# Second modulated layer with its weights scaled per sequence, its product and its transpose merged, and new instruction orders on all engines

## The diff under test

The weights of the second modulated layer are now made per sequence. POOL multiplies identity and gate weights by the demodulation factor of each sequence (`modulated_in`), PE multiplies that by the shared output weights (`modulated`), and DVE scales by the style on the way out of PSUM (`modulated_out`), which leaves a matrix of 128 x 136 per sequence in `wg`. Tokens and logits then come from one product of the attention output with `wg`; `att_style`, `out_product` and `z_out` are gone. The softmax reciprocals are copied to SBUF by ACT and `divide` reads the attention sums from PSUM. The layer's bias is added where the expert tiles are read (`tokens_in`) and, for the logits, in routing (`lbias`). Further: POOL adds the opposite products pairwise before DVE sums them, the subtraction of the maximum takes one DVE instruction per half instead of two, the exponent sums take one instead of two, and the last exponentials are computed over two slots. On PE the three style products stand first, before the filler products, of which there are fewer. The loop over stages is replaced on every engine by an order written out call by call. Some waits are added to fit the new orders; they are not all shown.

```diff
--- before.py
+++ after.py
-        attS = sb("attS", [P, GT])
+        rinvT = sb("rinvT", [P, GT])
         attT = sb("attT", [P, GT])
-        zT = sb("zT", [P, GT])
+        wg = sb("wg", [P, B, C + NE])
+        zbias = sb("zbias", [P, P])
+        lbias = sb("lbias", [P, NE])
...
+            def modulated_in(g):
+                gp.wait_ge(s_setup_done, 1)
+                gp.wait_ge(s_gate_sb, 1)
+                if g > 1:
+                    gp.wait_ge(s_wg_ps, g - 1)
+                scale = demod[:, 2, g * G:(g + 1) * G].unsqueeze(2).to_broadcast([P, G, C + NE])
+                gp.tensor_tensor(wg_in[g % 2][:, :, :], identg[:, :].unsqueeze(1).to_broadcast([P, G, C + NE]), scale,
+                                 ALU.mult).then_inc(s_wg_in, 1)
+
...
-                gp.tensor_tensor(qk8[:, :, :, :].rearrange("p k d h -> p (k d) h"), q, qo, ALU.mult).then_inc(s_qk8_sb, 1)
+                gp.tensor_tensor(qk8[:, :, :, :].rearrange("p k d h -> p (k d) h"), q, qo, ALU.mult).then_inc(s_qk8_all, 1)
+                gp.wait_ge(s_qk8_all, g + 1)
+                lo, hi = (qk8[:, :, i * D // 2:(i + 1) * D // 2, :].rearrange("p k d h -> p k (d h)") for i in range(2))
+                gp.tensor_tensor(qk4[:, :, :, :].rearrange("p k d h -> p k (d h)"), lo, hi, ALU.add).then_inc(s_qk8_sb, 1)
...
-            for s in range(NG + 5):
-                if 0 <= s - 1 < NG:
-                    opposite_products(s - 1)
-                    score_products(s - 1, 1)
-                if s - 4 == NG - 1:
-                    send(0, 0, 0)
-                    send(1, 1, 0)
-                if 0 <= s - 4 < NG:
-                    scatter(s - 4)
-                if 0 <= s - 1 < NG:
-                    last_value_products(s - 1)
-                if s < NG:
-                    gp.wait_ge(s_kext_sb, s + 1)
-                    score_products(s, 0)
-
-            send(2, 2, 0)
-            with gp.Fori(1, NS // 3) as i:
+            modulated_in(0); modulated_in(1); modulated_in(2); modulated_in(3); modulated_in(4)
+            score_products(0, 0); opposite_products(0); modulated_in(5); score_products(0, 1); score_products(1, 0)
+            score_products(1, 1); last_value_products(0); opposite_products(1); modulated_in(6); modulated_in(7)
+            score_products(2, 0); score_products(2, 1); opposite_products(2); last_value_products(1)
+            score_products(3, 0); score_products(3, 1); opposite_products(3); last_value_products(2); scatter(0)
+            score_products(4, 0); score_products(4, 1); opposite_products(4); last_value_products(3); scatter(1)
+            score_products(5, 0); score_products(5, 1); opposite_products(5); last_value_products(4)
+            score_products(6, 0); opposite_products(6); score_products(6, 1); last_value_products(5)
+            score_products(7, 0); opposite_products(7); last_value_products(6); score_products(7, 1); scatter(2)
+            scatter(3); scatter(4); last_value_products(7); scatter(5); scatter(6); send(0, 0, 0); send(1, 1, 0)
+            scatter(7); send(2, 2, 0); send(3, 0, 1); send(4, 1, 1); send(5, 2, 1); send(6, 0, 2); send(7, 1, 2)
+            send(8, 2, 2)
+            with gp.Fori(EARLY // 3, NS // 3) as i:
...
-            pe.wait_ge(s_consts, 1)
-            keep_busy(4)
             pe.wait_ge(s_caff_ld, 16)
             for j in range(3):
                 last = mm(ps_d[:, j * B:(j + 1) * B], affsT[:, j, :], condT[:, :], start=True, stop=True)
             last.then_inc(s_sty_ps, 1)
+            pe.wait_ge(s_consts, 1)
             pe.wait_ge(s_par_ld, 16)
-            keep_busy(2)
+            keep_busy(3)
+            pe.wait_ge(s_zbias, 1)
+            mm(ps_zl[:, 512 + 3 * B:512 + 3 * B + NE], zbias[:, :], gatew, start=True, stop=True)
             pe.wait_ge(s_sq_sb, 1)
             for j in range(3):
                 last = mm(ps_zl[:, 512 + j * B:512 + (j + 1) * B], sqT[:, j, :], styles2[:, j, :], start=True, stop=True)
             last.then_inc(s_dem_ps, 1)
 
+            def modulated(g):
+                pe.wait_ge(s_wg_in, g + 1)
+                if g:
+                    pe.wait_ge(s_wg_sb, g)
+                for k in range(G):
+                    last = mm(zl[:, k, 0:C + NE], matsT[:, 5, :], wg_in[g % 2][:, k, :], start=True, stop=True)
+                last.then_inc(s_wg_ps, 1)
...
-            def out_product(g):
+            def gate_and_tokens(g):
                 pe.wait_ge(s_attT_sb, g + 1)
-                mm(ps_d, matsT[:, 4, :], attT[:, :], start=True, stop=True).then_inc(s_z_ps, 1)
-
-            def gate_and_tokens(g):
-                pe.wait_ge(s_zT_sb, g + 1)
+                pe.wait_ge(s_rinvT_sb, g + 1)
                 if g:
                     pe.wait_ge(s_mine_sb, g)
+                    pe.wait_ge(s_base_sb, g + 1)
                 for k in range(G):
-                    last = mm(zl[:, k, 0:C + NE], zT[:, k * P:(k + 1) * P], identg[:, :], start=True, stop=True)
+                    last = mm(zl[:, k, 0:C + NE], attT[:, k * P:(k + 1) * P], wg[:, g * G + k, :], start=True, stop=True)
...
+            head_product(0); keep_busy(2, 512); modulated(0); keep_busy(1, 512); head_hidden(0); modulated(1)
+            head_out(0); modulated(2); tokens_x2(0); head_product(1); keys(0); modulated(3); tokens_keys(0)
+            head_hidden(1); modulated(4); head_out(1); score_sums(0, 0); tokens_x2(1); keys(1); score_tokens(0, 0)
+            head_product(2); tokens_keys(1); modulated(5); score_sums(0, 1); value_sums(0, 1); score_tokens(0, 1)
+            head_hidden(2); score_sums(1, 0); head_out(2); score_sums(1, 1); tokens_x2(2); keys(2); head_product(3)
+            value_sums(0, 0); score_tokens(1, 0); tokens_keys(2); value_sums(0, 2); score_tokens(1, 1)
+            head_hidden(3); modulated(6); value_sums(0, 3); head_out(3); modulated(7); score_sums(2, 0)
...
+            score_sums(6, 0); gate_and_tokens(4); tokens_x2(7); keys(7); score_tokens(6, 0); score_sums(6, 1)
+            tokens_keys(7); value_sums(5, 0); score_tokens(6, 1); value_sums(5, 3); value_sums(5, 1); ranks(4)
+            reciprocals(5); value_sums(5, 2); score_sums(7, 0); gate_and_tokens(5); value_sums(6, 0)
+            value_sums(6, 3); reciprocals(6); score_sums(7, 1); value_sums(6, 1); ranks(5); score_tokens(7, 0)
+            value_sums(6, 2); score_tokens(7, 1); gate_and_tokens(6); z_transpose(0, 0); ranks(6); up(0, 0)
+            z_transpose(0, 1); value_sums(7, 1); up(0, 1); z_transpose(0, 2); value_sums(7, 0); z_transpose(1, 0)
+            up(0, 2); reciprocals(7); value_sums(7, 3); value_sums(7, 2); down_next(0, 0); gate_and_tokens(7)
+            z_transpose(1, 1); down_next(0, 1); up(1, 0); ranks(7); up(1, 1); z_transpose(1, 2); z_transpose(2, 0)
+            up(1, 2); down_next(0, 2); up(2, 0); down_next(1, 0); z_transpose(2, 1); down_next(1, 1); up(2, 1)
+            down_next(1, 2); z_transpose(2, 2); up(2, 2); down_next(2, 0); down_next(2, 1); down_next(2, 2)
+            z_transpose(EARLY // 3, 0)
...
-            def exps2(g):
-                a_(ps_e[:, 2, :, :], ps_e[:, 2, :, :], ACT.Exp, scale=SCALE).then_inc(s_e2, 1)
+            def exps23(g):
+                act.wait_ge(s_sub_ps, 2 * g + 2)
+                act.wait_ge(s_e3, g + 1)
...
-            def att_style(g):
-                for k in range(G):
-                    act.wait_ge(s_av_ps[k], g + 1)
+            def reciprocals_in(g):
+                act.wait_ge(s_rinvT_ps, g + 1)
                 if g:
                     act.wait_ge(s_attT_sb, g)
-                affine4(attS, ps_av, of(styles, 2, g), 0.0).then_inc(s_attS_sb, 1)
-
-            def z_out(g):
-                act.wait_ge(s_z_ps, g + 1)
-                if g:
-                    act.wait_ge(s_zt_ps, g)
-                affine4(zT, ps_d, of(demod, 2, g), vec[:, 7:8]).then_inc(s_zT_sb, 1)
+                a_(rinvT[:, :], ps_d, ACT.Copy).then_inc(s_rinvT_sb, 1)
...
-                a_(zt[u][:, :], ps_z, ACT.Copy).then_inc(s_zt2_sb[u], 1)
+                a_(zt[u][:, :], ps_z, ACT.Identity, bias=vec[:, 7:8]).then_inc(s_zt2_sb[u], 1)
...
+            head_demod(0); head_mix(0); head_relu(0); head_style(1); x2_rows(0); keys_style(0); head_demod(1)
+            keys_out(0); head_mix(1); keys_extended(0); head_relu(1); diagonal(0); head_style(2); keys_style(1)
+            score_out(0, 0); x2_rows(1); keys_out(1); exps01(0); keys_extended(1); head_demod(2); score_out(0, 1)
+            head_mix(2); diagonal(1); head_relu(2); head_style(3); score_out(1, 0); exps3(0); exps23(0)
...
-                both = bass.AP(tensor=qk8, offset=half * 2 * D * HALF,
-                               ap=[[G * D * HALF, P], [D * HALF, 2], [0, 2], [1, HALF], [HALF, D]])
+                n = D // 2
+                both = bass.AP(tensor=qk4, offset=half * 2 * n * HALF,
+                               ap=[[G * n * HALF, P], [n * HALF, 2], [0, 2], [1, HALF], [HALF, n]])
...
-                for k in (2 * half, 2 * half + 1):
```

(110 more changed lines are left out.)

364 lines of the change are left out of this document (110 added, 254 removed).

## The computation

```python
def modulated_linear(x, s, aff_w, aff_b, w, b):
    style = s @ aff_w.T + aff_b
    w_mod = w[None, :, :] * style[:, None, :]
    demod = jax.lax.rsqrt(jnp.sum(w_mod * w_mod, axis=2) + EPS)
    w_mod = w_mod * demod[:, :, None]
    return jnp.einsum('bni,boi->bno', x, w_mod) + b

x = x + attn(cond(x))                       # modulated layer, shift mix, relu layer, decaying scan, out layer
kx = modulated_linear(x, s, k_aff_w, k_aff_b, k_w, k_b).reshape(B, N, H, D)
scores = einsum('bnhd,bnjd->bnhj', kx, kx) / sqrt(D)      # heads of one token against each other
out = einsum('bnhj,bnjd->bnhd', softmax(scores), kx).reshape(B, N, F)
z = modulated_linear(out, s, o_aff_w, o_aff_b, o_w, o_b)  # the second modulated layer
logits = z @ gate_w                                        # 8 experts, the best one per token
out = x + p_best * (gelu(z @ w1[e] + b1[e]) @ w2[e] + b2[e])
```

## Where the time went without the edit

| what | value |
|---|---|
| time, median of 3 runs | 297.39 us (295.88 to 297.87) |
| profiled execution, its own time | 295.57 us |
| its span | 293.8 us |
| PE matmul busy | 254.8 us (87%) |
| PE weight loads busy | 215.4 us (73%) |
| DVE busy | 210.7 us (72%) |
| ACT busy | 185.0 us (63%) |
| POOL busy | 167.3 us (57%) |
| PE filler products of 512 columns, in the first 40 us | 10.6 us |
| ACT `attS` (32 pieces) and `zT` (32 pieces) | 9.1 us and 11.9 us |
| DVE subtraction of the maxima (32 pieces) | 12.2 us |
| DVE exponent sums, one slot and three slots (8 each) | 4.7 us and 7.6 us |
| POOL product of 128x1792, of 128x256, one each | 3.45 us, 0.73 us |
| POOL issue of one of 32 row scatters | 0.98 us |
| mean granted TensorE clock | 0.968 of full speed |

### Its profile

The page is one execution under the profiler, slowest core; times in us unless marked ns, Lnnn a source line. Parts: engine busy times, 40 slices in busy tenths (PEclk is TensorE's granted clock), DMA queues, the critical chain, the costliest instruction groups (busy, mean ns, idle before and its releaser), DMA issues.

```text
span 293.8 us, 6386 instructions
## 1 busy us (share of the span) xinstructions
PE 254.8 (87%) x1813; PEld 215.4 (73%) x1814; DVE 210.7 (72%) x470; ACT 185.0 (63%) x509; POOL 167.3 (57%) x121
## 2 busy tenths in 40 slices
PE   4979789999999999999999887976839999999950
PEld 4623558778778787887788777965729999999940
DVE  1531497897997998989979989744844766767640
ACT  1648366686675776867746535577246888888820
POOL 4001829359089598596794985616662545544550
PEclk9999999999999999999999997998997999999995
DMA  6951010000100201301002023123453433434300
GB/s 176 395 214 36 2 37 0 8 31 0 38 0 3 108 2 40 90 0 72 3 0 74 1 48 98 45 64 101 148 161 82 98 95 90 107 100 104 82 11 0
DMA packets 17287, 20.31 MB, mean 69 GB/s; under 512 B 2854, under 2 KB 14186, under 8 KB 17008
## 3 DMA queue, kind: packets, MB, share of 16 engines
q1 hardware_dynamic: 14256, 13.32, 16.7%
q0 software_dynamic: 2784, 6.33, 6.0%
q10 hardware_dynamic: 224, 0.37, 0.4%
HBM read 12.49 MB, written 7.97 MB: 70 GB/s over the span
## 4 chain that ended last, share of the span: by engine, by line
PE 34%; POOL 26%; issue 18%; DVE 9%; ACT 5%; SPq 2%; DMA 2%; POOLq 1%; ACTq 1%; DVEq 0%
POOL qk L388 11%; POOL av L405 9%; PE ps_e L584 8%; PE bank L573 8%; PE bank L451 6%; POOL expert_rows L414 4%; PE bank L584 4%; PE ps_e L573 3%; PE bank L460 2%; DVE av L1026 2%; POOL qk L396 1%; ACT bank L698 1%; SPq L314 1%; PE ps_zl L555 1%; SPq L277 1%
## 5 line engine op out<-in xcount | busy, mean ns | idle before, releaser
L388 POOL TENSOR_TENSOR qk<-kext 128x1792 f32<-128x1792 f32 x16 | 55.3, 3454 | 24.4 <-ACT kext L761 24.4
L451 PE MATMUL bank<-identg,av 128*128 128x128 f32 x512 | 60.8, 275 | 4.1 <-POOL av L405 4.1
L451 PEld LDWEIGHTS bank<-identg,av 128*128 128x128 f32 x512 | 57.2, 143 | 9.6 <-POOL av L405 5.8
L421 POOL DMA_INDIRECT out_dram<-x2s,oid x39 | 38.3, 982 | 37.8 <-DVE x2s L1167 34.6
L405 POOL TENSOR_TENSOR av<-e,kext 128x2048 f32<-128x2048 f32 x8 | 34.6, 4321 | 37.5 <-ACT e L785 37.5
L1026 DVE TENSOR_TENSOR av<-ps_e,kext 128x2048 f32<-128x2048 f32 x24 | 54.7, 2282 | 0.2 <-ACT ps_e L779 0.2
L414 POOL DMA_INDIRECT expert_rows<-rows,pos x32 | 31.3, 979 | 18.6 <-DVE pos L1082 10.5
L584 PE MATMUL ps_e<-w2s,qk 128*128 x208 | 29.7, 287 | 5.1 <-ACT qk L839 5.1
L451 PEld LDWEIGHTS bank<-identg,qk 128*128 128x128 f32 x256 | 28.7, 143 | 6.7 <-issue 3.5
L573 PE MATMUL bank<-zt,w1t 128*128 128x128 f32 x208 | 28.9, 283 | 4.7 <-ACT zt L829 4.7
L451 PE MATMUL bank<-identg,qk 128*128 128x128 f32 x256 | 30.9, 274 | 1.3 <-POOL qk L388 1.1
(11 more groups left out here) (166 smaller groups left out, 492.8 us busy)
## 6 DMA issues: line engine op xcount, KB each, us to landing
rest<-expert_rows SPq DMA_DIRECT2D x39, 65.0 KB, 1.9
zin<-expert_rows SPq DMA_DIRECT2D x39, 64.0 KB
w1s<-in_w_dram SPq DMA_DIRECT2D x1, 2048.0 KB, 7.9
w2s<-in_w_dram SPq DMA_DIRECT2D x1, 2048.0 KB, 12.4
x_in<-in_xT_dram SPq DMA_DIRECT2D x7, 256.0 KB, 2.7
expert_rows<-tail SPq DMA_DIRECT2D x9, 129.0 KB, 3.3
out_dram<-x2s,oid POOLq DMA_INDIRECT x39
b2s<-in_b_dram SPq DMA_DIRECT2D x1, 512.0 KB, 13.2
```

The lines of the kernel that those rows point to most:

```text
L388: gp.tensor_tensor(dst, q, qo, ALU.mult).then_inc(s_qk_sb, 1)
L421: gp.indirect_dma_start(out_rows, bass.IndirectOffsetOnAxis(ap=oid[u][:, 0:1], axis=0), orow[u], None, bounds_check=T - 1, oob_is_err=Fals ...
L451: return mm(dst, src, ident, is_transpose=True, start=start, stop=stop)
```

## Expected

PE (115.1 of 120 us) and DVE (108.6) were taken to bound the steady groups, and PE the expert loop. 297.4 - 5 (steady work) - 7 (drain), start about 0, gave 285.4: predicted 285 us, 276 to 294.

## Timing with the edit

Change in run time: -5.2%.

The kernel took 281.06 us (280.36 to 281.92, 4 runs) against 296.63 us before on the same chips: a ratio of 0.948, 95% interval 0.942 to 0.954. The forecast was 285 us, 276 to 294. The profiled execution took 280.36 us, its span is 278.6 us. Ratios and intervals are formed from executions in the faster of the chip's two states alone, so a ratio can differ a little from the quotient of two medians.

The account below looks back on a forecast made before the run.

Parts of the forecast that it names:

- the terms of the instructions on PE, DVE and POOL: Steady part: PE loses about 5.8 us, DVE some 7 against about 2 added; POOL's scalings and sums about 1.2 and 0.5 each.
- The ACT term: ScalarE over the kernel: loses attS (9.1 us) and zT (11.9) for one copy a group of about 5.
- PE and DVE are full, so work taken off them comes off the time (-5 us): Steady sequence groups, 40 to 160 us: both full engines shed 5 to 6 us of work, counted as -5.
- the start moves by about 0: Kernel start, before the steady groups: the change was given about 0 us there.
- the drain gives back about 7 us, 4 of them by the shorter link: Drain, 160 to 220 us, PE idle 14.2: shorter attS, product and zT chain plus denser order return about 7 us.
- the other side, a late start by five scalings and late scatters (303 us): Start 6 us later, drain 5 longer, 5 gained between: near 303 us; any slower outcome got 0.07.

## Looking back

### Why the time came out as predicted, and where the reasons did not

**The main cause.** The 15.6 us (ratio 0.948, 0.942 to 0.954) come from the new orders and the merged output layer together, and from neither half of the change alone. With all the new arithmetic in the old orders the kernel took 307.0 us, with the old arithmetic in the new orders 298.7 us, against 281.1 us with both and 294.7 us for the kernel before on the chip of these two runs. In the steady stretch the new order keeps DVE and PE busy almost without open waits (period of a group, from scan to scan, 17.5 us instead of 19.8), and it does so only with the short output layer: with nothing changed in it but the old layer put back, VectorE waited 13.7 us for token rows and 5.9 us for the styled sums, the period was 18.8 us and the time 297.2 us. The new order also has a price. It runs the heads ahead, and the first division comes 13 to 14 us later, with the old layer, where no weights are made, as with the merged one. With the merged layer the eight divisions take 22.7 us less than before and pay for that; with the old layer in the new order they take 6 or 7 us less and do not.

**The time and range.** Forecast 285 us, 276 to 294; measured 281.1. The direction, the range and the terms of the instructions on PE, DVE and POOL held. The ACT term did not: it was put at 16 us less and was 10.6 (185.0 to 174.4 us). It left out the bias in the expert tiles' copies (3.6 us) and the exponentials over two slots (1.5 us).

**Step: PE and DVE are full, so work taken off them comes off the time (-5 us).** This step failed for the orders that it was read from. It took 115 us of matmul busy time in 120, and 109 of DVE, as a bound. With the lighter work in the old orders the period was 19.83 us against 19.80 before: what was taken off PE, DVE and ACT did not shorten it. The busy share hid this, since it hardly differs between a PE that does 830 products in 120 us (115.1 us busy) and one that does 919 (118.1). In the new order the step does hold, in part: one product more a group, about 1 us of PE, made the period 0.55 us longer and the kernel 4 us slower (285.1 us; 6 us slower when each is measured against the kernel before on its own chip); 0.95 us more of DVE a group made it 0.85 us longer and the kernel 4.4 us slower (285.4 us; 6 by the same measure). That the last value product came 5.4 us earlier, next to the forecast 5, is therefore luck: a figure met by another mechanism. Nor is it the whole of the shorter period: eight groups at 2.3 us less would be 18 us. The kernel after runs the heads ahead, so that the last scan comes 22 us earlier (129.2 instead of 151.3) while the first division comes at 67.6 us instead of 53.8, and it gives most of the scans' lead back before the last group.

**Step: the start moves by about 0.** Right for what it named. The first scan began at 17.96 us instead of 18.14, and POOL's first score products at 28.6 instead of 28.2 although five scalings of 1.09 us stand ahead of them: POOL had waited there 24.4 us for its first keys. The three style products placed first gained no more than this 0.2 us. What the step did not see is the first division, 13.8 us later by the new order.

**Step: the drain gives back about 7 us, 4 of them by the shorter link.** Right in kind, too small. From the last value product to the last positions the kernel before took 24.3 us and the kernel after 11.8, 12.5 us less, of which 2.7 were lost again before the end: 9.8 where 7 were forecast. The link from the last division to the first routing instruction alone fell from 8.5 to 2.7 us, 5.8 where 4 were forecast; 3.4 us fell ahead of the division and 3.1 behind the routing's start. The forecast summed the instructions of the link; it left out that they wait for their place on an engine that is busy with expert tiles. The old second product had its input at 195.6 us and started at 198.5, behind an early tile's products.

**Step: the other side, a late start by five scalings and late scatters (303 us).** Little of it happened. The scatters moved behind the last score products were late enough that PE stood idle 3.0 us for the rows of the first early tile, and TensorE's granted clock fell behind it. But PE took these rows at 169.1 us, against 175.6 before. Slower outcomes existed, but by another way: the new weights in the old orders held up the first groups by 10 us (the fourth scan at 82.3 us instead of 72.1). PE and DVE make them in turns there, and they must be done before the first reciprocals.

**What sets the old period.** The theory that it is the sum of DVE's work and its open waits fell. With the new arithmetic in the old orders, and the reciprocals moved so that the wait of 1.1 us at the division went away, the period fell by 0.23 us and the wait turned up at the next opposite sums. What fits is a round over four engines: exponentials, 4.3 us of value products on POOL, 3.7 us of transposes on PE, the relu layer's product queued behind them, score sums, division and subtraction, 19.8 us in all. The kernel after takes POOL's value products one group later, and POOL's wait for exponentials fell from 37.5 us to 1.3. That this one move opened the round is argued from the traces; no run moved it alone. Nor is it enough: with the old arithmetic in the new orders that wait was down to 7.0 us too, and the period was 19.0 us.

**What of the old layer costs 16 us in the new order.** PE's product is 4 to 6 us: with one spare product a group the kernel took 285.1 us instead of 281.1. ACT's two passes are 3 or 4 us, if anything: with 20 us of spare work on ACT the kernel took 284.1 us instead of 281.1, and the intervals overlap. The rest, by subtraction and if the parts add, is its length: from the value sums to the rows it changes the engine six times instead of three, each time to its place in an in-order queue. In the Trainium skill, "PSUM — Partial Sum Buffer", section "Engine vs sequencer instructions", says that the queues of ScalarE, VectorE and GpSimd are strictly first in, first out. The trace agrees: with the old layer DVE stood idle 4.1 us at one routing instruction whose tokens were not there, until 203.8 us. An addition on DVE whose product PE had finished at 201.1 us stood behind it and ran at 205.3. The old layer was not given an order made for it, so 16 us are its price in this order, not a price in general.

### What to carry to other kernels

A new instruction order and lighter work with a shorter chain can each be worth nothing and be worth 5% together. In this kernel the order that leaves the busiest engines hardly idle worked only with the short link, and lighter work did not pay in the old order, whose period it did not touch. An order that starts one stage later must win that back in the groups that follow. Before work is counted as time, measure the period of the loop and follow one round of waits through all engines, GpSimd too; a busy share of 96% on TensorE is no proof of a bound. To find out, put each half back alone, and add a spare instruction to each engine in turn.

### What the runs showed of the hardware beyond this

A bias that comes from memory makes a small instruction on ScalarE dearer. The expert tiles' copy of 128x128, before with `Copy`, and after with `Identity` and the layer's bias:

```profile
L829 ACT ACTIVATE zt<-bank 128x128 f32<-128x128 f32 x39 | 10.1, 260 | 5.1 <-PE bank L451 5.1
```

```profile
L831 ACT ACTIVATE zt<-bank,pars 128x128 f32<-128x128 f32 x39 | 13.7, 352 | 11.8 <-PE bank L472 11.8
```

That is 92 ns each; function and bias changed together. The Trainium skill, "ScalarE: Activation LUTs", section "What ACT_TABLE_LOAD costs", states about 93 ns for each pointer operand, and the trace agrees. In the loop it cost nothing that shows: PE does 176 products in 20 us before (250 to 270 us) and after (230 to 250).

TensorE's clock fell in the drain of both kernels, behind stretches in which PE stood idle for part of the time. The kernel after, in stretches around the wait for the first early rows:

```profile
core 0: us, PE busy (x) PEld busy (x) DVE busy (x) ACT busy (x) POOL busy (x), PEclk, DMA share, GB/s
...
160.00:170.00 10.00, 5.40 (x45) 4.99 (x42) 9.28 (x33) 3.42 (x11) 7.68 (x8) 0.87 0.38 114
170.00:175.00 5.00, 5.00 (x28) 5.00 (x28) 4.79 (x4) 1.22 (x3) 4.49 (x2) 0.57 0.43 119
175.00:180.00 5.00, 5.00 (x48) 5.00 (x47) 3.89 (x8) 3.12 (x7) 3.70 (x4) 1.00 0.41 105
```

PE was busy 5.4 of 10 us, then the mean granted clock of the next 5 us was 0.57, near the lower of its two levels (1.2 of 2.4 GHz), and PE did 28 products where it did 48 in the 5 us after. It fell again ahead of the loop: PE was busy 2.5 us of 200 to 205, and from 205 to 210 the granted clock was 0.50, with 19 products. The kernel before shows the same: busy 2.9 us of 175 to 180, then a clock of 0.70 and 33 products in 5 us, then 1.00 and 48.
